# Two-layer graph attention: the first stage re-dealt around an early scale of the first wc, VectorE's masks in other steps, the last tile turned behind the context ahead of it

**Profile.** How to read it: one execution, slowest core, us unless ns; L and a number is a source line. 1 busy time by engine, 2 the same in 40 slices (tenths; PEclk the granted TensorE clock), 3 DMA queues, 4 the chain that set the end, 5 groups by cost and what they waited for, 6 DMA issues and landing times.

```text
span 704.7 us, 14761 instructions
## 1 busy us (share of the span) xinstructions
PE 688.6 (98%) x5113; PEld 503.5 (71%) x5113; DVE 632.1 (90%) x1293; ACT 510.1 (72%) x832; POOL 478.1 (68%) x806
## 2 busy tenths in 40 slices
PE   8799999999999999999999999999999999999996
PEld 7476677777677777767777677777767777776775
DVE  5899898999999998999999899899999999888887
ACT  4677688777776788877776878877777677777662
POOL 3646776777766767667667676676766666767676
PEclk9999999999999999999999999999999999999999
DMA  8696689789999889899999997998999986566464
GB/s 326 217 219 135 146 218 235 172 179 204 225 204 225 186 184 229 172 211 190 221 212 194 205 204 193 229 174 179 221 206 205 205 191 134 120 138 133 106 150 120
DMA packets 351298, 134.15 MB, mean 190 GB/s; under 512 B 325492, under 2 KB 342904, under 8 KB 351224
## 3 DMA queue, kind: packets, MB, share of 16 engines
q1 hardware_dynamic: 349936, 131.63, 83.6%
q10 hardware_dynamic: 1128, 1.05, 0.4%
q0 software_dynamic: 160, 0.52, 0.2%
HBM read 43.52 MB, written 8.39 MB: 74 GB/s over the span
## 4 chain that ended last, share of the span: by engine, by line
PE 88%; DVE 5%; issue 3%; POOL 2%; ACT 2%; POOLq 0%; DVEq 0%; ACTq 0%
PE proj_ps L1091 22%; PE ctx_ps L1231 14%; PE ctx_ps L1230 14%; PE ctx_ps L1229 14%; PE scores_ps L1187 7%; PE scores_ps L1188 7%; PE scores_ps L1190 7%; DVE masked_scores L965 1%; PE ctx_ps L1091 1%; DVE halves L981 1%; POOL nodes L644 1%; ACT probs_ps L753 1%; PE scores_ps L1237 0%; POOL centred L641 0%; POOL normed L638 0%
## 5 line engine op out<-in xcount | busy, mean ns | idle before, releaser
L1229 PE MATMUL ctx_ps<-z,landing 128*128 128x256 f16 x1024 | 279.3, 273 | 0.2 <-DVE y L1009 0.2
L1230 PE MATMUL ctx_ps<-z,landing 128*128 128x256 f16 x1024 | 279.2, 273 | 0.0
L1231 PE MATMUL ctx_ps<-z,landing 128*128 128x256 f16 x1024 | 279.2, 273 | 0.0
L965 DVE CUSTOM_DVE_ANT_0 masked_scores<-scores_ps,penalty 128x1024 f32<-128x1024 f32 x128 | 155.9, 1218 | 29.6 <-PE scores_ps L1190 27.5
L753 ACT ACTIVATE probs_ps<-masked_scores,exp_bias,minus_scale 128x1024 f32<-128x1024 f32 x127 | 153.5, 1208 | 4.2
L981 DVE SCALAR_TENSOR_TENSOR halves<-probs_ps,halves 128x1024 f16<-128x1024 f32 x127 | 154.8, 1219 | 0.0
L773 ACT ACTIVATE halves<-probs_ps 128x1024 f16<-128x1024 f32 x127 | 128.7, 1013 | 2.2
L630 POOL TENSOR_TENSOR var_eps<-moments,eps 128x1 f32<-128x1 f32 x124 | 28.2, 227 | 149.5 <-DVE moments L1032 149.5
L1229 PEld LDWEIGHTS ctx_ps<-z,landing 128*128 128x128 f16 x1024 | 100.0, 98 | 19.0 <-DVE y L1009 0.7
L1230 PEld LDWEIGHTS ctx_ps<-z,landing 128*128 128x128 f16 x1024 | 100.0, 98 | 18.2
L1231 PEld LDWEIGHTS ctx_ps<-z,landing 128*128 128x128 f16 x1024 | 100.0, 98 | 11.8
(11 more groups left out here) (137 smaller groups left out, 1034.7 us busy)
## 6 DMA issues: line engine op xcount, KB each, us to landing
adj_in<-in_adj SPq DMA_DIRECT2D x56, 512.0 KB, 4.6
nodes<-in_x SPq DMA_DIRECT2D x32, 256.0 KB, 3.4
out<-nodes SPq DMA_DIRECT2D x31, 256.0 KB, 2.8
nodes<-in_adj SPq DMA_DIRECT2D x8, 512.0 KB, 8.3
landing<-halves SPq DMA_TRANSPOSE x127, 3.8
xT<-x_halves SPq DMA_TRANSPOSE x56, 3.9
landing<-in_L_gnn_Wc ACTq DMA_DIRECT2D x2, 256.0 KB, 8.4
landing<-in_L_gnn_Wq ACTq DMA_DIRECT2D x2, 128.0 KB, 5.8
```

The lines of the kernel that those rows point to most:

```text
L965: nc.vector.tensor_tensor_reduce(out=masked_scores[:, :], in0=scores_ps[:, :], in1=penalty[s % 2][:, t, :], scale=-1.0 / SCALE, scalar=3e3 ...
L1229: nc.tensor.matmul(ps, high, zz[:, i, 0, :], start=i == 0, stop=False)
L1230: nc.tensor.matmul(ps, high, zz[:, i, 1, :], start=False, stop=False)
L1231: done = nc.tensor.matmul(ps, low, zz[:, i, 0, :], start=False, stop=i == TILES - 1)
```

**Timings so far.**

| what | value |
|---|---|
| time, median of 3 runs (lowest to highest) | 707.39 us (704.95 to 707.4) |
| the profiled execution: time, span | 706.49 us, 704.7 us |
| busy, share of the span: PE, DVE, ACT, POOL | 98%, 90%, 72%, 68% |
| chain that ended last: PE, DVE, issue | 88%, 5%, 3% |
| mean granted TensorE clock, as a share of full speed | 0.997 |
| GpSimd waiting for VectorE's scales between 12 and 75 us | 30.6 us in 3 waits, the longest 14.5 us |
| VectorE busy from 20 to 25, 40 to 45, 65 to 70 us | 4.33, 5.00, 5.00 us |
| VectorE's two reductions of weights (`sums`, wc of both layers; wqk of the second) | 1.21 us, 0.68 us |
| VectorE's three wide operations of the second `weight_scale` (maximum, exponent, w_up) | 0.80, 1.14, 0.97 us |

**Reference program.**

```python
mask = rel_edges == 0
for k in range(L):                                    # L = 2, FF = 128
    q = jnp.einsum('bnd,fd->bnf', x, Wq[k]) + bq[k]
    kk = jnp.einsum('bnd,fd->bnf', x, Wk[k]) + bk[k]
    scores = jnp.einsum('bof,bif->boi', q, kk) / SCALE
    scores = jnp.where(mask, -10000000000.0, scores)
    attn = jax.nn.softmax(scores, axis=2)
    attn = jnp.where(mask, 0.0, attn)
    ctx = jnp.einsum('boi,bid->bod', attn, x)
    ctx = jnp.einsum('bnd,ed->bne', ctx, Wc[k])
    x = layer_norm(x + ctx, ln_g[k], ln_b[k])
```

**Change tried.** The scale of wc's first layer is found among the first projections, and that wc becomes one of the groups made ahead of step 0; q's second half takes a place in step 2. The sums that the second layer's scales need are made by ScalarE instead of VectorE. `weight_scale` handles its columns one operation each. GpSimd makes all eight even masks; VectorE makes the odd ones in steps 0, 2, 4, 5, 6, 7, 8 and 10. The second layer's scale of x is found in step 6 instead of 5, and GpSimd's products of it stand behind its fourth norm. In the last stage the exponentials of every other tile go to `late_probs` in place of `probs_ps`, the last tile is turned behind the context two tiles ahead of it, and the last two contexts stand in their natural order.

```diff
-    AHEAD = [("wqk", 0), ("xT", 0), ("xT", 1), ("xT", 2), ("xT", 3), ("q", 0), ("k", 0), ("k", 1), ("q", 1)]
-    BEHIND = [("reach", 0), ("wc", 0)]
-    FIRST_SCHEDULE = [[], [("z", 0, 0), ("z", 1, 0), ("peak", 1, 0)],
-                      [("z", 2, 0), ("z", 3, 0), ("wqk", 1, 0), ("wc", 1, 0)],
-                      [("xT", 0, 1), ("xT", 1, 1)], [("xT", 2, 1), ("xT", 3, 1)], [("z", 0, 1), ("z", 1, 1)],
-                      [("q", 0, 1), ("k", 0, 1)], [("k", 1, 1)]]
+    AHEAD = [("wqk", 0), ("xT", 0), ("xT", 1), ("xT", 2), ("xT", 3), ("q", 0), ("k", 0), ("k", 1), ("wc", 0)]
+    FIRST_SCHEDULE = [[("reach", 0, 0), ("z", 0, 0)],
+                      [("z", 1, 0), ("z", 2, 0), ("wqk", 1, 0), ("z", 3, 0), ("peak", 1, 0)],
+                      [("q", 1, 0), ("wc", 1, 0)], [("xT", 0, 1), ("xT", 1, 1)], [("xT", 2, 1), ("xT", 3, 1)],
+                      [("z", 0, 1), ("z", 1, 1)], [("q", 0, 1)], [("k", 0, 1), ("k", 1, 1)]]
...
-    FIRST_GROUPS = len(AHEAD + BEHIND)
+    FIRST_GROUPS = len(AHEAD)
...
-        EARLY_BY_POOL = 2 * TILES - 4
-        EARLY = EARLY_BY_POOL // 2
+        EARLY = TILES
+        ODD_MASKS = {0: 1, 2: 3, 4: 5, 5: 7, 6: 13, 7: 15, 8: 9, 10: 11}
+        RELOADS = {0: [0, 1], 1: [2, 4], 2: [6], 3: [3], 5: [5], 6: [7]}
+
+        def early_mask_with(n):
+
+            return n // 2 + 1 if n % 2 == 0 else list(ODD_MASKS.values()).index(n) + 1
...
-        W_UP_MADE = (3, 9)
-        W_DONE = (6, 13)
+        W_UP_MADE = (3, 16, 9, 16)
+        W_DONE = (6, 20)
+        W_FLOOR = (4, 17)
+        WC_DONE = 10
...
+        def probs_of(last, g):
+
+            return late_probs if last and g > STEPS - TILES and g % 2 else probs_ps[:, :]
...
-            for n in range(0, EARLY_BY_POOL, 2):
+            for n in range(0, 2 * TILES, 2):
                 make_penalty(nc.gpsimd, pool.wait_ge, 0, n, early_penalties)
-                if n == TILES - 2:
+                if n == TILES:
                     scale_products(1, 1, 0)
-                    pool.wait_ge(weight_step, W_DONE[1])
+                    pool.wait_ge(weight_step, WC_DONE)
                     pool.wait_ge(z_scaled, 1)
                     z_products(1, 1, 0)
...
-            scale_products(NG, 1, 1)
-            z_products(NG, 1, 1)
...
+                    if p == 0 and u == 3:
+                        scale_products(NG, 1, 1)
+                        z_products(NG, 1, 1)
...
-                    late = last and g == LATE
-                    if g > 0 and not late:
-
-                        act.wait_ge(lows16_made, p * STEPS + g)
+                        act.wait_ge(reach_made, 2)
+                    if g > 0:
+
+                        act.wait_ge(lows16_made, p * STEPS + g - (last and g > STEPS - TILES))
...
-                    nc.scalar.activation(late_probs if late else probs_ps[:, :], masked_scores[:, :], ACT.Exp,
+                    nc.scalar.activation(probs_of(last, g), masked_scores[:, :], ACT.Exp,
...
+            act.wait_ge(later_peaks_made, 2)
+            act.wait_ge(wqk_arrived[1], 32)
+            nc.scalar.activation(magnitudes[:, :], wqk_in[:, 1].rearrange("p m d -> p (m d)"), ACT.Abs,
+                                 accum_out=sums[:, 1:2]).then_inc(later_sums_made, 1)
+            act.wait_ge(later_sums_made, 1)
+            act.wait_ge(wc_arrived, 16 * L)
+            nc.scalar.activation(magnitudes[:, :], wc_in[:, 1].rearrange("p a d -> p (a d)"), ACT.Abs,
+                                 accum_out=sums[:, L + 1:L + 2]).then_inc(later_sums_made, 1)
...
-                        nc.vector.tensor_reduce(out=reach[:, 1:2 * L],
-                                                in_=bank(n)[:, 0:(2 * L - 1) * P].rearrange("p (a c) -> p a c", c=P),
+                        nc.vector.tensor_reduce(out=reach[:, 1:2 * L:L],
+                                                in_=bank(n)[:, 0:L * P].rearrange("p (a c) -> p a c", c=P),
                                                 axis=AX.X, op=ALU.max).then_inc(proj_split, 1)
                         dve.wait_ge(proj_split, p * PAIR_GROUPS + (n + 1))
-                        weight_scale(1, 1, 2 * L)
+                        weight_scale(WC_DONE, [1, L + 1], 1, 1)
                         reach_floor(1)
-                        dve.wait_ge(weight_step, W_DONE[1])
-                        dve.wait_ge(scale_step, 4)
-                        nc.vector.tensor_tensor(z_down[:, 0:1], x_down[:, 0:1], w_c_down[:, 0:1],
-                                                ALU.mult).then_inc(z_scaled, 1)
                         continue
...
+            def weight_scale(done, cols, of_qk, of_c):
+
+                n, each = len(cols), [slice(c, c + 1) for c in cols]
+                for c in each:
+                    nc.vector.tensor_single_scalar(reach[:, c], reach[:, c], LEAST_WEIGHT,
+                                                   ALU.max).then_inc(weight_step, 1)
+                dve.wait_ge(weight_step, done + n)
+                for c in each:
+                    nc.vector.tensor_single_scalar(reach_exponent[:, c], reach[:, c].bitcast(int32), EXPONENT,
+                                                   ALU.bitwise_and).then_inc(weight_step, 1)
+                dve.wait_ge(weight_step, done + 2 * n)
+                for c in each:
+                    nc.vector.tensor_scalar(w_up[:, c].bitcast(int32), reach_exponent[:, c], -1.0,
+                                            (254 + HALF_UP) * ONE_BIT, ALU.mult, ALU.add).then_inc(weight_step, 1)
+                if of_qk is not None:
+                    qk = slice(of_qk, of_qk + 1)
+                    nc.vector.reciprocal(inverse_reach[:, qk], reach[:, qk]).then_inc(weight_step, 1)
+                    nc.vector.tensor_scalar(w_qk_up[:, qk].bitcast(int32), reach_exponent[:, qk], -1.0,
+                                            (254 + HALF_UP - SHIFT) * ONE_BIT, ALU.mult, ALU.add).then_inc(weight_step, 1)
+                    nc.vector.tensor_scalar(w_qk_down[:, qk].bitcast(int32), reach_exponent[:, qk], 1.0,
+                                            (SHIFT - HALF_UP) * ONE_BIT, ALU.mult, ALU.add).then_inc(weight_step, 1)
+                if of_c is not None:
+                    nc.vector.tensor_scalar(w_c_down[:, of_c:of_c + 1].bitcast(int32),
+                                            reach_exponent[:, L + of_c:L + of_c + 1], 1.0,
...
-                if last and g - 1 == LATE:
-
-                    for h in range(2):
-                        dve.wait_ge(late_highs, h + 1)
-                        nc.vector.scalar_tensor_tensor(out=late_part(1, h), in0=late_bank(h), scalar=UP,
-                                                       in1=late_part(0, h),
-                                                       op0=ALU.mult, op1=ALU.subtract).then_inc(late_lows, 1)
-                elif exists(p, last, g - 1):
+                if exists(p, last, g - 1) and not (last and g - 1 == LATE):
...
-                if s == 0:
-                    for n in [2 * t + 1] if 2 * t < EARLY_BY_POOL else [2 * t, 2 * t + 1]:
-                        make_penalty(nc.vector, dve.wait_ge, p, n, penalties)
+                if p == 0 and g in ODD_MASKS:
+                    make_penalty(nc.vector, dve.wait_ge, 0, ODD_MASKS[g], penalties)
...
+                if last and g - 2 == LATE:
+
+                    for h in range(2):
+                        dve.wait_ge(late_highs, h + 1)
...
-                if p == 0 and g == 5:
+                if p == 0 and g == 6:
...
-            nc.vector.tensor_reduce(out=sums[:, L:2 * L], in_=wc_in, axis=AX.XY, op=ALU.add,
+            nc.vector.tensor_reduce(out=sums[:, L:L + 1], in_=wc_in[:, 0], axis=AX.XY, op=ALU.add,
                                     apply_absolute_value=True).then_inc(sums_made, 1)
-            projections(0, False, AHEAD_GROUPS[FIRST_Q:FIRST_Q + 2])
-            dve.wait_ge(wqk_arrived[1], 32)
-            nc.vector.tensor_reduce(out=sums[:, 1:2], in_=wqk_in[:, 1], axis=AX.XY, op=ALU.add,
-                                    apply_absolute_value=True).then_inc(sums_made, 1)
-            projections(0, False, AHEAD_GROUPS[FIRST_Q + 2:])
+            projections(0, False, AHEAD_GROUPS[FIRST_Q:FIRST_Q + 1])
+            dve.wait_ge(weights_spread, 2)
+            nc.vector.tensor_reduce(out=reach[:, L:L + 1], in_=probs_ps[:, 0:P], axis=AX.X,
+                                    op=ALU.max).then_inc(reach_made, 1)
+            dve.wait_ge(reach_made, 2)
+            weight_scale(W_DONE[0], [L], None, 0)
+            projections(0, False, AHEAD_GROUPS[FIRST_Q + 1:])
+            dve.wait_ge(weight_step, WC_DONE)
+            dve.wait_ge(scale_step, 4)
+            nc.vector.tensor_tensor(z_down[:, 0:1], x_down[:, 0:1], w_c_down[:, 0:1], ALU.mult).then_inc(z_scaled, 1)
...
-            for group in AHEAD_GROUPS[FIRST_Q:]:
+            for group in AHEAD_GROUPS[FIRST_Q:FIRST_Q + 2]:
+                projection(0, False, *group)
+            pe.wait_ge(sums_made, 2)
```

(94 more changed lines are left out.)

31 lines of the change are left out of this document (14 added, 17 removed).

**Estimate beforehand.** TensorE, never idle from 100 to 680 us, was taken as the bound there, with VectorE nearly always busy in the first 80 us. Sum: 707.4 - 4.5 (first stage) - 1.0 (end) = 701.9 us, range 697.5 to 706.5 us.

**After the run.** Run time went down by 0.85%.

The changed kernel takes 700.36 us (median of 4 runs, 700.31 to 700.59) against 707.14 us for the kernel before (704.95 to 707.40): the ratio is 0.9915, with a 95% interval from 0.9900 to 0.9929. That is 6.8 us less. The profiled execution took 700.40 us and its span is 698.3 us.

The account below looks back on a forecast made before the run.

Parts of the forecast that it names:

- What bounds the ends: Whole kernel: TensorE never idle from 100 to 680 us, so only the first 80 and last 20 us can give time.
- The wait for wc's scale: First stage: z can follow step 0's scores, removing 5.1 us from reach to z, partly returning as earlier VectorE work.
- VectorE's load: First 80 us: VectorE nearly always busy; four masks leaving the first stage save about 3.5 us, moved reductions 1.3 us.
- the 4.5 us that the prediction gave the first stage: First stage: gain from the earlier scale and less VectorE work, after new scale operations take some back, 4.5 us.
- The prediction's two VectorE terms: First stage: four masks off VectorE, about 3.5 us, and reductions moved to ScalarE, 1.3 us.
- GpSimd's wait: First stage: GpSimd's longest wait for a scale, 14.5 us, lies where it takes two masks; no gain was given.
- The new single-column operations: First stage: new scale operations on VectorE take back some of the gain, each between 0.15 and 1.15 us.
- strongest way to a slower kernel: Ten scale operations at 1.15 us beside GpSimd's masks, 11.5 against 2.9 us removed: near 711 us; chance of slower 0.08.
- The end: Last 20 us: turning behind an earlier context and exponentials alternating between two places fill most of TensorE's idling, 1 us.

**Why the prediction was right, and which of its terms were not.**

The prediction was 701.9 us, 5.5 us less than before, with a range from 697.5 to 706.5 us; measured were 700.36 us, 6.8 us less than the four runs of the kernel before beside it. Against that kernel's medians beside the experiments (706.40 and 706.21 us) it is 6.0 and 5.9 us less. The direction and the range held. The main cause of the gain is that TensorE no longer waits for the scale of the first wc, which is now found ahead of step 0: with the masks and the start of the norms put back, the changed kernel still took 701.74 us, and its step 16 came 4.15 us sooner than before, of the 6.06 us of the whole change. (A step is placed by the start of VectorE's masked scores, counted from TensorE's row of dummy products ahead of the first q; step 16 begins the third stage.)

**What bounds the ends.** The prediction said that only the first 80 us and the last 20 us could give time. That held: the lead was 6.05 us at step 16 and 6.06 us at step 119.

**The wait for wc's scale.** The prediction said that z would follow step 0's scores instead of standing 5.1 us behind the scale. That happened, and TensorE is busy for 4.54 us from 25 to 30 us where it was busy for 1.73 us. But it gave the wait no figure of its own, and did not see that it cost twice. TensorE stood still for 3.57 us, and then ran at 1.2 GHz for a while: 12 z products took 2.74 us and take 1.32 us now. In the kernel before, filling the wait with 15 dummy products kept the clock at 1.00 and brought step 16 1.56 us sooner, with nothing else changed. The Trainium skill, page "TensorE: Matmul & The Clock Gate", section "Part 1: The HAM clock gate (the "warmup" mystery)", says that the array's default state is throttled to 1.2 GHz and that activity releases it; the trace agrees, with the mean clock of 0.82 from 25 to 30 us behind the idle stretch and 1.00 with the dummies in it.

**VectorE's load was priced too high; this is the term that failed.** Within the 4.5 us that the prediction gave the first stage, it took 3.5 us off for four masks leaving VectorE and 1.3 us for two reductions. The load did shrink by about that much: the stage's masks went from 8.9 to about 5.5 us. The time did not follow. With the masks dealt as before the changed kernel took 700.65 us, 0.3 us more, and lost 0.62 us at step 16, though this put back only 1.9 us of masks, as the ten took 7.4 us there. With the two reductions alone moved, the kernel before took 706.15 us against 706.21 us. A busy share near 5.00 of 5 us had been read as a bound. VectorE works through its list in order and can fall behind without holding TensorE up for as long: with the masks dealt as before it was 1.83 us later at step 9 but 0.62 us at step 16, and TensorE was busy throughout from 40 to 110 us. What it did cost arose where TensorE still had gaps: between 25 and 35 us it was busy for 8.12 us in place of 8.68 us.

The prediction's two VectorE terms, 4.8 us together, thus stand against 0.6 us that the runs show for the masks and nothing for the reductions alone; the wait with its clock, left without a figure, gave 4.15 us together with what was regrouped around it. That 4.5 us for the stage came near the 6.06 us measured is luck.

**GpSimd's wait.** The prediction named the 14.5 us wait for a scale, but gave it no time. It was worth 1.29 us at step 16: with GpSimd's products of the second layer's scale ahead of the norms again (and the masks as before) the time went from 700.65 to 701.74 us. Before the change, GpSimd's first norm could start only at 59.5 us, the fourth tile was ready at 76.15 us, and ScalarE and with it the next stage waited for that. In the changed kernel the first norm starts at 47.49 us, and TensorE goes from 8.41 to 10.00 us busy between 70 and 80 us. Timelines of GpSimd, before and after:

```profile
58.30 0.19 POOL L581 TENSOR_TENSOR qk_up<-x_up,w_qk_up 128x1 f32<-128x1 f32 x1 [14.50 <-DVE x_down L898]
```

```profile
47.49 0.19 POOL L634 TENSOR_TENSOR var_eps<-moments,eps 128x1 f32<-128x1 f32 x1 [0.81 <-DVE moments L1035]
```

**The new single-column operations.** The prediction's strongest way to a slower kernel put 1.15 us on each of ten new scale operations. The first four took 0.14 to 0.15 us each and those behind step 0's masked scores 0.21 to 0.22 us a pair, so the loss did not come about. They ran while GpSimd made a mask, so that GpSimd is at work is not enough to slow them.

**The end.** Forecast was 1.0 us for two things: turning the last tile behind an earlier context, and exponentials written alternately to two places. Measured was 0.35 us. From step 119 to the end of the span the three profiled kernels with the new end need 54.15 to 54.24 us, the five with the old one 54.47 to 54.50 us. The mechanism was right up to its last step: from step 123 to 127 the masked scores come mostly 3.92 us apart in place of 4.15 us, since an exponential no longer waits for VectorE to be done with the one before it, and the lead grows from 6.06 to 6.66 us by step 127. TensorE's 1.03 us of idling before the turning went as well:

```profile
690.65 1.09 PE L1207 MATMUL proj_ps<-ident,adj_in 128*128 128x128 f32 x8 [1.03 <-ACT adj_in L753]
```

But 0.3 us were given back behind step 127. The traces put it down to a new wait, which no run took away by itself. The context of two tiles ahead now waits for VectorE's y, which stands behind the lows of the last tile but one. Timelines of TensorE and VectorE after the change:

```profile
684.30 0.28 PE L1234 MATMUL ctx_ps<-z,landing 128*128 128x256 f16 x1 [0.81 <-DVE y L1013]
```

```profile
682.16 1.22 DVE L986 SCALAR_TENSOR_TENSOR halves<-probs_ps,halves 128x1024 f16<-128x1024 f32 x1
...
683.77 0.47 DVE L1013 SCALAR_TENSOR_TENSOR y<-ctx_ps,weight,nodes 128x256 f32<-128x256 f32 x1
```

**The sum.** By the traces: 4.15 us for the early scale and its regrouping, 1.29 for the start of the norms, 0.62 for the masks, 0.35 for the end, together 6.4 us, the difference of the two spans (704.7 and 698.3 us). These are steps from one kernel to the next, so they add up by construction, and the split holds for their order: the norms' term was measured with the old masks and the masks' term with the new norms. One run is independent of that order: masks and norms together, put into the kernel before, gave 1.82 us at step 16, where the two terms here make 1.91 us. The Trainium skill, page "Trainium Kernel Development and Optimization", section "Performance Expectations", warns that matmul busy time is a bad metric of how close a kernel is to its limit; here it went from 688.6 to 686.6 us while the span lost 6.4 us.

**What to carry to other kernels.**

Where TensorE sets the pace, price a change by the stretches in which TensorE stands still or runs at the lower clock, not by the busy share of the engine beside it. In the first stage a VectorE that looked full lost some 3.4 us of masks and 1.2 us of reductions. Putting the masks back cost 0.6 us, and moving the reductions alone gave nothing. One wait of 3.57 us on TensorE with the clock behind it was worth 4.15 us together with the regrouping that came with it. A wait that can't be removed can at least be filled: 15 dummy products kept the clock and gave 1.56 us in the trace (1.2 us in the medians), but count their time first, since 32 of them made the kernel 1.8 us slower. In an engine's list in order, put what waits for a late value behind the work that doesn't, as with GpSimd's first four norms.

**What the runs showed of the hardware.**

The spread of the kernel before goes with the clock. In its 34 runs beside the experiments the times fall into three groups: 6 at 704.9 to 705.2 us with a mean granted clock of 0.999 to 1.000, 20 at 706.0 to 706.6 us with 0.995 to 0.998, and 8 at 707.4 us with 0.993 or 0.994. The three groups look like the same idle stretch followed by no fall of the clock, by a short one or by a longer one; only one run, of the middle group, was traced, so this is inferred from the mean clocks. It fits that the ten runs with 15 dummy products in the stretch took 704.16 to 705.53 us at 0.998 to 1.000. The changed kernel has no such stretch, and its four runs lie within 0.28 us at 0.998 or 0.999. Against the best group of before the change is worth 4.6 us, against the worst 7.0 us.

VectorE's three `TENSOR_SCALAR` operations of 128x3 behind step 0's masked scores took 0.80, 1.14 and 0.97 us in the kernel before, while the same operations on 128x1 took 0.13 to 0.22 us in the changed kernel. GpSimd was making masks of some 3.6 us at both times. The Trainium skill, page "SBUF — State Buffer", section "Who interferes with whom", says that a VectorE instruction in a 2-port mode and a GpSimd instruction contend for a shared pair of ports, which whoever issues first gets for the whole instruction while the other is fully blocked. The rows do not tell the mode of an operation, and the traces agree with that rule in part. GpSimd's masks ran from 21.98 to 25.62 us and from 25.57 us on, and the second slow operation ended at 25.64 us, with the first mask. With 32 dummy products in the kernel before, it began earlier, took 1.76 us and again ended with the mask (25.18 and 25.16 us):

```profile
23.22 0.17 DVE L859 TENSOR_SCALAR reach<-reach 128x3 f32<-128x3 f32 x1
23.42 1.76 DVE L862 TENSOR_SCALAR reach_exponent<-reach 128x3 int32<-128x3 int32 x1
```

But the first and the third slow operation ended at 24.47 and 26.65 us, in the middle of a mask. And VectorE's own mask at 28.13 us ran in 0.68 us inside GpSimd's second one, which took 4.12 us in place of 3.64 us. In these places the measurement decides against a block for the whole instruction. The one-column operations of the changed kernel were not held up at all beside a mask:

```profile
23.91 0.21 DVE L873 TENSOR_SCALAR reach_exponent<-reach 128x1 int32<-128x1 int32 x2
24.16 0.21 DVE L877 TENSOR_SCALAR w_up<-reach_exponent 128x1 int32<-128x1 int32 x2
```

```profile
22.00 7.21 POOL L336 TENSOR_SCALAR penalty<-nodes 128x1024 bf16<-128x1024 int32 x2
```

The width is what differs in their form; whether it is the cause was not isolated, and one of the three wide ones took only 0.17 us in the run with 32 dummies.
